# Pair weights in 128 loads of two blocks instead of 40 of up to eight

## The chip, the cores and the metric

The kernel runs on one core of one Trainium2 chip. Its time is the device time of one execution in microseconds (us), the median over runs. A core has five engines that run side by side and meet at semaphores: TensorE (PE: matmul; its weight loads are PEld), VectorE (DVE), ScalarE (ACT), GpSimd (POOL) and SyncE (SP). SP computes nothing here: it issues transfers, strictly in the order of its program, and 16 DMA engines carry them out.

## The reference

For 1024 samples, 32 categorical fields are looked up in 32 tables of 64-wide rows. Every one of the 496 field pairs has a 64 x 64 weight matrix, and a sample's pair value is a bilinear form of its two embeddings. The 496 values and 16 dense inputs go through a small network.

```
e = stack([tbl_f[ids[:, f]] for f in range(32)], axis=1)        # 1024 x 32 x 64
z = einsum('bne,hne,bnh->bn', e[:, ROW], kernel, e[:, COL])     # 1024 x 496
h = concatenate([z, dense_ctx], axis=1)                         # 1024 x 512
h = relu(h @ W_top1 + b_top1)
h = relu(h @ W_top2 + b_top2)
y = h @ W_top3
```

## The kernel before

**Chunks, quads and units.** The batch goes through in four chunks of 256 samples. The 32 fields are eight quads of four fields. POOL gathers the embeddings, one indirect transfer for a field and 128 samples (line 384), eight for a quad and chunk. When a quad's eight have landed, PE transposes them (line 601) and DVE copies them into `emb` (line 505). Then the pairs of that quad with itself and with all earlier quads follow as units. An "inner" unit holds the pairs within the quad, a "fields" unit multiplies by weights that stand still on PE, and a "batch" unit has the samples standing (line 618) and is summed along rows by ACT (line 443), a few by DVE (line 561) or POOL (line 402). PE makes a unit (lines 618, 633) in one of three PSUM buffers `bil`, DVE multiplies it with the other embedding (lines 517, 526, 533 to 537), and PE later sums the products of inner and fields units into `z_ps` with a selector matrix (line 653, `reduce_batch`). At a chunk's end the row sums are added (line 670), and the network (lines 680, 685, 690) of the chunk runs among the units of the next; that of the last chunk runs at the end (lines 716, 740, 748).

**Dense inputs.** The 16 dense inputs have no stage of their own. They are written as rows into the spare half of the tile `inner`: two transfers of 1 KB for each quad and chunk (`place_dense`, line 350). The reduction of that quad's inner unit carries them into `z_ps`, so it waits for them on PE: `dense_placed[n % IN_RING]`. Quads are numbered on over the chunks, n = 0 to 31, and `inner` is a ring of four, so quad 4 takes over the place of quad 0 and waits until that has been reduced.

**Pair weights.** All weights stay in SBUF in `k_sb`: 256 blocks of 64 x 128, of which 128 lie on partitions 0 to 63 and 128 on 64 to 127. They are loaded once, in the first chunk, in quad order: quad k needs 4k + 2 blocks a side. `load_k(k)` cuts them into pieces of K_DMA blocks, two transfers (one a side) for a piece, all counted on `k_loaded[k]`; PE waits for the full count ahead of the first unit of quad k.

**The order on SP.** It is written out by hand, and it is what the change touches: the ids; the weights of quad 0; identity and selector; dense rows of quads 0 to 3; the weights of quads 1 to 3; those of quads 4 to 7, each behind a wait until DVE has copied quad k - 4; the network's weights and biases (lines 364 to 368, 1.5 MB); and only then the dense rows of quads 4 to 31.

```
for k in range(1, 4):
    load_k(k)
for k in range(4, QUADS):
    sp.wait_ge(emb_kept, k - 3)
    load_k(k)
sp.dma_start(w1_sb[:, :, :], ...)          # then w2, w3, b1, b2
for n in range(IN_RING, NQUAD):
    place_dense(n)
```

Of the kernel before, what the change touches and what calls it, by code (L numbers as in the profile page):

```python
# [91 lines left out]
SEL_WIDTH = 30 + 32  # L92

EMB_RING = COUPLES + 4
K_DMA = 8


def emb_at(q, c):
# [159 lines left out]
def interaction_tower(nc, ids, tables, dense_rows, k_blocks, w1, b1, w2, b2, w3, ident, selector, y):  # L258
    ctx = ExitStack()
    with ctx:  # L260
# [70 lines left out]
        def _(sp):  # L331
            sp.dma_start(ids_sb[:, :, :], ids.rearrange("(p t) f -> p t f", p=P)).then_inc(ids_loaded, 16)

            def load_k(k):
                for first in range(2 * k * k, 2 * (k + 1) * (k + 1), K_DMA):
                    last = min(first + K_DMA, 2 * (k + 1) * (k + 1))
                    for s in range(2):
                        sp.dma_start(k_sb[s * EMBED:(s + 1) * EMBED, first:last, :].rearrange("p n h -> p (n h)"),
                                     k_blocks[:, (s * 2 * NPART + first) * P:(s * 2 * NPART + last) * P])\
                          .then_inc(k_loaded[k], 16)  # L340
# [243 lines left out]
        def _(pe):  # L584
# [21 lines left out]
            def bilinear(u):  # L606
                q, (kind, part, t) = u // NU, UNITS[u % NU]
                k, m, c = PARTS[part]
                if kind == "inner":
                    if q == 0:  # L610
                        pe.wait_ge(k_loaded[k], 32 * -(-(4 * k + 2) // K_DMA))
                    pe.wait_ge(emb_kept, q * QUADS + k + 1)
# [192 lines left out]
```

## Time and profile before

| what | us |
|---|---|
| median of three runs | 429.27 (428.91 to 429.29) |
| span of the profiled execution, first to last instruction | 426.9 |
| median less that span (start and end of an execution) | 2.4 |
| PE busy | 382.8 (90%) |
| DVE busy | 331.9 (78%) |
| ACT busy | 324.5 (76%) |
| POOL busy | 282.3 (66%) |

The profiled execution's own time is not listed beside its span; it is taken as the span and the 2.4 us that the median of the runs lies above it. Busy shares are means over the whole span: the first 48 us, in which tables and weights come in, look quite unlike the rest, so the rows below are cut by stage. Busy PE is not PE at its peak, since the ends of matmuls are modelled. The granted clock of TensorE is 1.00 in all stages.

### The profile page before, as it was taken

How to read it: one execution, taken by the hardware profiler on the slowest of the kernel's cores; microseconds unless marked ns; L12 is line 12 of the kernel's file. 1: busy time of each engine (PE TensorE's matmuls, PEld its weight loads, DVE VectorE, ACT ScalarE, POOL GpSimd, SP SyncE). 2: the span in 40 equal slices, each digit the busy share in tenths (PEclk: the TensorE clock that was granted, in tenths of full speed). 3: DMA queues.
4: the chain of work that ended last, by engine and by line, in shares of the span. 5: the costliest groups of instructions: out<-in, count | busy, mean ns of one | idle time of the engine just before them, and what ended most of it. 6: DMA issues, size and time to landing. Idle time of an engine off the chain costs nothing.

```text
span 426.9 us, 9631 instructions
## 1 busy us (share of the span) xinstructions
PE 382.8 (90%) x2912; PEld 220.4 (52%) x2912; DVE 331.9 (78%) x360; ACT 324.5 (76%) x2626; POOL 282.3 (66%) x336
## 2 busy tenths in 40 slices
PE   0234899999989999999989999999989999999997
PEld 0113345454554656455655656455655656455656
DVE  1022999999988767999889767999889767999831
ACT  1000499999993999999953999999953999995731
POOL 5777777777774777667777877787777876063200
PEclk9999999999999999999999999999999999999999
DMA  4777893111110111101111111111111010000000
GB/s 119 147 169 158 198 262 83 29 26 30 26 29 12 24 29 27 28 12 24 22 29 29 20 26 30 26 20 25 21 30 27 20 28 15 2 2 1 2 2 0
DMA packets 13637, 19.29 MB, mean 45 GB/s; under 512 B 5584, under 2 KB 6928, under 8 KB 13584
## 3 DMA queue, kind: packets, MB, share of 16 engines
q1 hardware_dynamic: 5392, 10.27, 10.3%
q0 software_dynamic: 8192, 8.40, 9.8%
q8 instruction: 23, 0.38, 0.4%
q14 instruction: 30, 0.25, 0.2%
HBM read 18.65 MB, written 0.00 MB: 44 GB/s over the span
## 4 chain that ended last, share of the span: by engine, by line
PE 73%; ACT 9%; DVE 6%; POOL 5%; issue 4%; DMA 2%; DVEq 0%
PE bil L633 29%; PE bil L618 16%; PE z_ps L653 15%; ACT rows_prod L443 9%; POOL gathered L384 5%; PE side_ps L680 5%; PE side_ps L685 3%; DVE prod L526 2%; PE bil L601 2%; DMA gathered<-in_tbl,ids_sb 1%; PE bil L716 1%; DVE rows_prod L517 1%; PE z_ps L670 1%; PE bil L740 1%; DVE prod L533 1%
## 5 line engine op out<-in xcount | busy, mean ns | idle before, releaser
L443 ACT ACTIVATE rows_prod<-rows_prod 128x64 f32<-128x64 f32 x1296 | 309.6, 244 | 70.7 <-DVE rows_prod L517 70.5
L384 POOL DMA_INDIRECT gathered<-in_tbl,ids_sb x256 | 242.4, 947 | 79.4 <-issue 75.1
L443 ACT ACTIVATION_READ_ACCUMULATOR rows_prod<-rows_prod 128x1 f32 x1296 | 246.8, 190 | 0.0
L526 DVE TENSOR_TENSOR prod<-bil,emb 128x1024 f32<-128x1024 f32 x128 | 153.0, 1217 | 38.1 <-PE bil L633 37.7
L633 PE MATMUL bil<-emb,k_sb 64*128 64x256 f32 x1280 | 167.4, 393 | 6.9 <-DVE emb L505 5.3
L633 PEld LDWEIGHTS bil<-emb,k_sb 64*128 64x128 f32 x1280 | 119.9, 190 | 73.2 <-issue 29.3
L517 DVE TENSOR_TENSOR rows_prod<-bil,gathered 128x1024 f32<-128x1024 f32 x96 | 114.5, 1215 | 2.9 <-PE bil L618 2.6
L618 PE MATMUL bil<-k_sb,emb 64*128 64x512 f32 x384 | 96.4, 602 | 0.0
L653 PE MATMUL z_ps<-prod,sel_sb 128*32 128x512 f32 x576 | 82.5, 602 | 0.0
L402 POOL TENSOR_TENSOR rows_prod<-rows_prod 128x512 f32<-128x512 f32 (+4 forms) x60 | 36.4, 607 | 42.9 <-DVE rows_prod L517 39.0
L618 PEld LDWEIGHTS bil<-k_sb,emb 64*128 64x128 f32 x384 | 34.4, 187 | 23.7 <-DVE prod L526 12.5
L601 PE MATMUL bil<-ident_sb,gathered 64*128 64x64 f32 x256 | 15.2, 241 | 33.8 <-DMA gathered<-in_tbl,ids_sb 33.8
L505 DVE COPY emb<-bil 128x512 f32<-128x512 f32 x32 | 21.8, 681 | 28.8 <-PE bil L601 28.7
L601 PEld LDWEIGHTS bil<-ident_sb,gathered 64*128 64x128 f32 x256 | 11.5, 145 | 54.7 <-issue 34.9
L653 PEld LDWEIGHTS z_ps<-prod,sel_sb 128*32 128x32 f32 x576 | 13.8, 108 | 36.8 <-issue 19.5
L533 DVE TENSOR_TENSOR prod<-bil,emb 128x512 f32<-128x512 f32 x32 | 21.8, 683 | 8.2 <-PE bil L633 8.2
L653 PE MATMUL z_ps<-inner,sel_sb 128*32 128x512 f32 x64 | 25.2, 605 | 0.0
L680 PE MATMUL side_ps<-z_sb,w_sb 128*128 128x256 f32 x96 | 22.3, 386 | 0.0
L453 ACT ACTIVATE z_sb<-z_ps 128x512 f32<-128x512 f32 x8 | 4.7, 592 | 21.5 <-PE z_ps L670 20.2
L680 PEld LDWEIGHTS side_ps<-z_sb,w_sb 128*128 128x128 f32 x96 | 17.7, 190 | 5.4 <-issue 3.3
L535 DVE TENSOR_TENSOR inner<-bil,emb 64x256 f32<-64x256 f32 x32 | 13.7, 428 | 0.4
L537 DVE TENSOR_TENSOR inner<-bil,emb 64x256 f32<-64x256 f32 x32 | 13.3, 417 | 0.4
(33 smaller groups left out, 80.4 us busy)
## 6 DMA issues: line engine op xcount, KB each, us to landing
k_sb<-in_k_blocks SPq DMA_DIRECT2D x24, 256.0 KB, 4.9
gathered<-in_tbl,ids_sb POOLq DMA_INDIRECT x256, 2.5
k_sb<-in_k_blocks SPq DMA_DIRECT2D x8, 192.0 KB, 5.8
inner<-in_dense_rows SPq DMA_DIRECT2D x64, 1.0 KB
w_sb<-in_w SPq DMA_DIRECT2D x1, 1024.0 KB
k_sb<-in_k_blocks SPq DMA_DIRECT2D x8, 64.0 KB, 4.6
w_sb<-in_w SPq DMA_DIRECT2D x1, 512.0 KB
ids_sb<-in_ids SPq DMA_DIRECT2D x1, 128.0 KB, 2.1
```

Source lines behind the costliest of these rows:

```text
L384: pool.indirect_dma_start(gathered[:, q % 2, t, field * EMBED:(field + 1) * EMBED], None, tables[field], bass.IndirectOffsetOnAxis(ap=ids_ ...
L402: pool.tensor_tensor(rows[:, :, 0:width], rows[:, :, 0:width], rows[:, :, width:2 * width], ALU.add)\
L443: last = act.activation(row, row, ACT.Copy, accum_out=z_rows[:, t, half, col:col + 1])
L505: dve.tensor_copy(out, banks).then_inc(emb_kept, 1)
L517: dve.tensor_tensor(rows_prod[:, v % ROWS_RING, :, :].rearrange("p (j x) h -> p j (x h)", j=2), x_y[:, :, :], row.to_broadcast([P, 2, BANK ...
L526: dve.tensor_tensor(out, x_y[:, :, :], both.to_broadcast([P, 2, BANK]), ALU.mult)\
L533: dve.tensor_tensor(out[:, 0, :].rearrange("p (j b) -> p j b", j=2), x_y[:, :, 0:CHUNK], emb[:, a:a + 1, :].to_broadcast([P, 2, CHUNK]), A ...
L601: last = pe.transpose(bil[BANKS_OF["quad", n]][:, s, at:at + EMBED], gathered[rows, q % 2, t, (2 * k + c) * P:(2 * k + c + 1) * P], ident_ ...
L618: last = pe.matmul(out[:, s, :], emb[rows, emb_at(q, m), t * P:(t + 1) * P], k_sb[rows, 2 * part:2 * part + 4, :].rearrange("p n h -> p (n ...
L633: last = pe.matmul(out[:, s, i * CHUNK:(i + 1) * CHUNK], k_sb[rows, n, :], emb[rows, emb_at(q, j), :], start=True, stop=True)
L653: last = pe.matmul(z_ps[32 * col:32 * (col + 1), :], sel_sb[:, 30 - r:62 - r], moving, start=r == 0, stop=bank == 0 and r == 30, tile_posi ...
L680: last = pe.matmul(bank[:, j * CHUNK:(j + 1) * CHUNK], w1_sb[:, g, n * P:(n + 1) * P], z_sb[:, g, :], start=g == 0, stop=g == GROUPS - 1)
```

## The change

A piece of weights is two blocks instead of eight: 64 partitions x 1024 bytes, 64 KB, instead of up to 64 x 4096 bytes, 256 KB. The bytes, their places and the order in which they come stay. The count that PE waits for is worked out from the same constant (line 611), so it goes up with the number of transfers.

```
-K_DMA = 8
+K_DMA = 2
```

The lines that read the constant:

```
for first in range(2 * k * k, 2 * (k + 1) * (k + 1), K_DMA):
    last = min(first + K_DMA, 2 * (k + 1) * (k + 1))
    for s in range(2):
        sp.dma_start(k_sb[s * EMBED:(s + 1) * EMBED, first:last, :]..., k_blocks[...]).then_inc(k_loaded[k], 16)
...
pe.wait_ge(k_loaded[k], 32 * -(-(4 * k + 2) // K_DMA))
```

Only SP's program is another. Ahead of the place where the network's weights are issued, it read before, for quads 6 and 7 (`64x1024` is a transfer of 64 partitions and 1024 elements, 256 KB):

```order
L338 DMA k_sb<-in_k_blocks 64x1024 [waits emb_kept]
L338 DMA k_sb<-in_k_blocks 64x1024 x5
L338 DMA k_sb<-in_k_blocks 64x256 x2
L338 DMA k_sb<-in_k_blocks 64x1024 [waits emb_kept]
L338 DMA k_sb<-in_k_blocks 64x1024 x5
L338 DMA k_sb<-in_k_blocks 64x768 x2
L364 DMA w_sb<-in_w 128x4x512
L365 DMA w_sb<-in_w 128x4x256
L366 DMA w_sb<-in_w 128x2
L367 DMA b_sb<-in_b 128x4
L368 DMA b_sb<-in_b 128x2
L350 DMA inner<-in_dense_rows 1x256 [waits batch_reduced]
```

From the first load of quad 1 on it now reads:

```order
L338 DMA k_sb<-in_k_blocks 64x256 x30
L338 DMA k_sb<-in_k_blocks 64x256 [waits emb_kept]
L338 DMA k_sb<-in_k_blocks 64x256 x17
L338 DMA k_sb<-in_k_blocks 64x256 [waits emb_kept]
L338 DMA k_sb<-in_k_blocks 64x256 x21
L338 DMA k_sb<-in_k_blocks 64x256 [waits emb_kept]
L338 DMA k_sb<-in_k_blocks 64x256 x25
L338 DMA k_sb<-in_k_blocks 64x256 [waits emb_kept]
L338 DMA k_sb<-in_k_blocks 64x256 x29
L364 DMA w_sb<-in_w 128x4x512
L365 DMA w_sb<-in_w 128x4x256
L350 DMA inner<-in_dense_rows 1x256 [waits batch_reduced]
```

Between the dense rows of quad 3 and the network's first weight there stood 38 issues and now stand 126; all that follows has moved back by 88 issues. The two loads of quad 0 were of two blocks before and are as they were.

PE's program is the same in both. In the first chunk, behind the first units of quad 4, it reads (`dense_placed0` is the semaphore of quads 0, 4, 8 and so on; `k_loaded5` counts the weights of quad 5):

```order
L653 MATMUL z_ps<-prod,sel_sb 32x512 [waits unit_multiplied]
L653 MATMUL z_ps<-inner,sel_sb 32x512 [waits dense_placed0]
L653 MATMUL z_ps<-prod,sel_sb 32x512 x2
L601 MATMUL bil<-ident_sb,gathered 128x64 [waits unit_multiplied,quad_gathered5]
L601 MATMUL bil<-ident_sb,gathered 128x64 x7
L633 MATMUL bil<-emb,k_sb 128x256 [waits unit_multiplied]
L633 MATMUL bil<-emb,k_sb 128x256 x3
L618 MATMUL bil<-k_sb,emb 128x512 [waits unit_multiplied]
L618 MATMUL bil<-k_sb,emb 128x512
L633 MATMUL bil<-emb,k_sb 128x256 [waits emb_kept,k_loaded5]
```

Nothing has moved here: the wait for the dense rows of quad 4 stands ahead of the first use of the weights of quad 5, and everything else of PE stands behind it.

## Rows read from the trace of the kernel before

**Rows 1.** The page: span, and busy us, share and instructions by engine.

```profile
span 426.9 us, 9631 instructions
PE 382.8 (90%) x2912; PEld 220.4 (52%) x2912; DVE 331.9 (78%) x360; ACT 324.5 (76%) x2626; POOL 282.3 (66%) x336
```

**Rows 2.** Stretches: window, length, busy us by engine (instructions), clock, DMA share, GB/s.

```profile
0.00:20.00 20.00, 0.94 (x10) 0.81 (x12) 2.09 (x3) 1.28 (x1) 13.09 (x18) 1.00 0.61 137
20.00:48.00 28.00, 12.90 (x80) 7.64 (x80) 11.35 (x16) 0.00 (x0) 21.29 (x23) 1.00 0.77 171
...
68.20:129.40 61.20, 59.21 (x474) 31.12 (x473) 58.85 (x64) 61.12 (x509) 46.36 (x49) 1.00 0.14 28
129.40:225.00 95.60, 94.19 (x734) 54.69 (x738) 81.39 (x89) 83.73 (x681) 67.72 (x81) 1.00 0.12 23
```

**Rows 3.** The chain of waits from 44 to 130 us: start, us, what.

```profile
48.51 38.32 ACT rows_prod L443 x320
```

**Rows 4.** Weight loads on SP, whole span and 8.3 to 9.6 us: issue ns min/median/max.

```profile
L338 SPq DMA_DIRECT2D k_sb<-in_k_blocks x40: 465/597/612, 1.2 to 54.3; - x40
...
L338 SPq DMA_DIRECT2D k_sb<-in_k_blocks x3: 596/597/597, 7.8 to 9.0; - x3
```

**Rows 5.** DMA issues from 8.3 to 9.6 us: count, KB each, us to landing.

```profile
k_sb<-in_k_blocks SPq DMA_DIRECT2D x1, 256.0 KB, 4.8
k_sb<-in_k_blocks SPq DMA_DIRECT2D x2, 64.0 KB, 4.6
```

**Rows 6.** SP in order of time: start, us of all, line, transfer, count.

```profile
5.97 0.47 SPq L338 DMA_DIRECT2D k_sb<-in_k_blocks  x1
...
49.88 4.98 SPq L338 DMA_DIRECT2D k_sb<-in_k_blocks  x8
54.90 0.60 SPq L364 DMA_DIRECT2D w_sb<-in_w  x1
...
57.92 2.10 SPq L350 DMA_DIRECT2D inner<-in_dense_rows  x3
```

**Rows 7.** SP's waits of the whole span (total us, times, longest); DVE's fourth copy.

```profile
SPq L338 <- DVE emb L505: 25.4, 4, 7.4
...
49.16 0.69 DVE L505 COPY emb<-bil 128x512 f32<-128x512 f32 x1 [0.68 <-PE bil L601]
```

**Rows 8.** The first two weight loads (64 KB each): us from issue to landing.

```profile
DMA to landing us min/median/max: 2.2/2.3/2.3
```

**Rows 9.** PE in order of time at quad 4 (in brackets: idle before).

```profile
57.84 0.46 PE L601 MATMUL bil<-ident_sb,gathered 64*128 64x64 f32 x8 [0.69 <-DMA gathered<-in_tbl,ids_sb]
...
67.71 0.59 PE L618 MATMUL bil<-k_sb,emb 64*128 64x512 f32 x2
68.23 0.62 PE L653 MATMUL z_ps<-prod,sel_sb 128*32 128x512 f32 x1
68.24 0.62 PE L653 MATMUL z_ps<-inner,sel_sb 128*32 128x512 f32 x1
```

**Rows 10.** Stretches as in group 2, for DMA share and GB/s.

```profile
6.00:8.00 2.00, 0.00 (x0) 0.00 (x0) 0.00 (x0) 0.00 (x0) 1.69 (x2) 1.00 0.38 108
...
58.00:60.00 2.00, 2.00 (x22) 1.42 (x22) 1.77 (x3) 2.00 (x19) 1.39 (x3) 1.00 1.04 225
60.80:66.00 5.20, 5.20 (x38) 1.98 (x35) 4.75 (x7) 5.20 (x45) 3.94 (x5) 1.00 1.09 331
66.00:66.50 0.50, 0.50 (x6) 0.26 (x4) 0.50 (x1) 0.50 (x6) 0.50 (x1) 1.00 0.45 90
66.50:67.00 0.50, 0.50 (x6) 0.12 (x2) 0.50 (x2) 0.50 (x6) 0.29 (x1) 1.00 0.04 4
```

**Rows 11.** The page's DMA issues: the network's two large weights (count, KB each).

```profile
w_sb<-in_w SPq DMA_DIRECT2D x1, 1024.0 KB
...
w_sb<-in_w SPq DMA_DIRECT2D x1, 512.0 KB
```

**Rows 12.** PE in order of time: chunk 1's quad 4, network pieces, ends of chunks.

```profile
129.37 1.08 PE L670 MATMUL z_ps<-ident_sb,z_rows 128*32 128x128 f32 x32
...
161.36 0.62 PE L653 MATMUL z_ps<-inner,sel_sb 128*32 128x512 f32 x1
...
165.49 3.72 PE L685 MATMUL side_ps<-h_sb,w_sb 128*128 128x256 f32 x16
...
209.37 1.05 PE L690 MATMUL side_ps<-w_sb,h_sb 128*128 128x1 f32 x8
...
224.88 1.06 PE L670 MATMUL z_ps<-ident_sb,z_rows 128*32 128x128 f32 x32
```

**Rows 13.** PE in order of time, behind an idle stretch and in full run.

```profile
38.34 0.69 PE L601 MATMUL bil<-ident_sb,gathered 64*128 64x64 f32 x8 [7.04 <-DMA gathered<-in_tbl,ids_sb]
38.82 4.25 PE L633 MATMUL bil<-emb,k_sb 64*128 64x256 f32 x24
...
69.23 0.46 PE L601 MATMUL bil<-ident_sb,gathered 64*128 64x64 f32 x8
...
71.41 3.03 PE L633 MATMUL bil<-emb,k_sb 64*128 64x256 f32 x24
```

**Rows 14.** Quad 0: its last gather, PE's wait; gathers of all (us to landing).

```profile
12.05 0.95 POOL L384 DMA_INDIRECT gathered<-in_tbl,ids_sb  x1 [0.30 <-issue]
...
18.18 0.69 PE L601 MATMUL bil<-ident_sb,gathered 64*128 64x64 f32 x8 [18.18 <-DMA gathered<-in_tbl,ids_sb]
...
gathered<-in_tbl,ids_sb POOLq DMA_INDIRECT x256, 2.5
```

## The prediction

> **What bounds the kernel now.** I read the page first, then the stretches, then the chain of waits, then SP in order of time. PE is busy 90% of the span [rows 1], but not evenly: 0.94 of the first 20 us and 12.90 of the next 28, against 59.21 of 61.20 from 68.2 to 129.4 and 94.19 of 95.60 in the second chunk [rows 2]. The start waits for gathers; the rest of the first chunk is tight on three engines (PE 59.21, DVE 58.85, ACT 61.12 of 61.20 [rows 2]), and from 48.5 to 86.8 the chain runs along ACT's row sums [rows 3]; later chunks are PE's. So a delay of PE after 48 us is hardly got back. The change adds work to SP alone, which computes nothing, and the question is whether any of the things that SP delivers comes late. Three kinds pass through it in the first chunk: weights of quads, the network's weights, and the dense rows from quad 4 on, last in line.
>
> **The issue of a load.** A load takes SP 597 ns whatever its size: the 40 have a median of 597 [rows 4], and the two of 64 KB issued between 8.3 and 9.6 us [rows 5] are among three of 596 to 597 [rows 4]. From start to start it is more: eight from 49.88 to the network's first weight at 54.90 take 5.02 us [rows 6], of which the first, behind a wait, was short (465 to 472 ns [rows 4, 6], with the gap 0.51), so 4.51 / 7 = 0.64 for the others. Before, 38 loads from 5.97 to 54.90 took 48.93 us, of which 25.4 were waits for DVE's copies in four places [rows 6, 7]: SP had time to spare. Now 126 loads stand there. Issued without a break they take 0.51 + 125 x 0.64 = 80.5 us and end at 5.97 + 80.5 = 86.5, 31.6 us later than 54.90. The four waits are past by the time SP comes to them: the fourth, in front of quad 7's 30 loads at 86.5 - 30 x 0.64 = 67.3, is for a copy that ended at 49.16 + 0.69 = 49.85 [rows 7].
>
> **The weights themselves are in time.** Quad 4's are issued by 5.97 + 48 x 0.64 = 36.7 and land some 2.3 us later [rows 8], at 39; quad 4 was transposed only at 57.84 [rows 9]. Those of quads 5 to 7 are first used behind the stall of the next paragraph, by when all have landed (86.5 + 2.3 = 88.8). I cost them at nothing; the cover is the 19 us from 39 to 57.84 for quad 4. Nor does the data pace matter: 64 KB at the 225 GB/s of the stretch full of weight loads [rows 10] is 0.29 us, under half of 0.64.
>
> **What is late: the dense rows of quad 4.** Before, SP issued them at 57.92 [rows 6], behind 1.57 MB of network weights (1024 and 512 KB [rows 11]), and the queue ran dry at about 66.3: 331 GB/s until 66.0, then a share of 0.45 for half a us and 0.04 after [rows 10]. PE used them at 68.24, with no idle time of its own ahead of it [rows 9]. The slack was about 2 us. Now:
> - the network's first weight is issued at 86.5;
> - data begin to move 1.5 us behind an issue: the load issued at 5.97 fills with the gathers 0.38 of the 2 us from 6 to 8 [rows 10], 0.76 us, of which gathers, at the share of 0.14 that they have later almost alone [rows 2], make 0.28; so it moved for about 0.5 us, from 7.5 on. That gives 88.0;
> - 1.57 MB at 331 GB/s less the 28 that the gathers move [rows 2, 10] take 5.2 us: 93.2;
> - small tensors, dense rows and their signal 0.5 us, since the queue was empty that soon [rows 10]; the bounds are 0 and 2.2, from 66.0 to PE's use at 68.24. That gives 93.7.
>
> PE takes its program in order, so all of its work stands behind this wait from 68.24, or from some us earlier if the start gets quicker, to 93.7. DVE drains the three buffers and stops, ACT sums its five waiting units and stops, POOL gathers on and gains nothing, as its later waits are for units of PE. Dense rows of quads 5 to 7 follow within a us and their reductions come later, so there is one stall, not four.
>
> **What is given back.** From 68.24 to the end there were 426.9 - 68.24 = 358.7 us. Behind the stall ACT has no backlog, and the same units in chunk 1, where ACT has room, took 224.88 - 161.36 = 63.52, less 3.72 and 1.05 for two pieces of the network that chunk 0 lacks, so 58.7, against 129.37 - 68.24 = 61.1 in chunk 0 [rows 9, 12]: 2.4 us at most. DVE, 96% busy there, allows less than that; I take 1.5 (bounds 0 and 2.4). Against it stands a slow restart of PE. The granted clock reads 1.00 in every stretch [rows 2], yet behind 7.04 us of idleness eight transposes took 0.69 instead of 0.46 us and 24 matmuls 4.25 instead of 3.03 [rows 13], as at the lower of PE's two levels, 1.2 instead of 2.4 GHz. That is 1.5 us, and the work behind the stall is of the same kind: 1.5 (bounds 0 and 2). The two cancel.
>
> **Sum.** Span 93.7 + 358.7 - 1.5 + 1.5 = 452.4, and with the 2.4 us around the span, by which the median of the runs exceeds it, 454.8 against 429.3: slower by 25.5 us, 6%.
>
> **Bounds of the unshown.** A row of 126 loads without a break is not in the trace. At the cheapest load that it shows, 465 ns [rows 4] and 0.04 gap, they end at 5.97 + 63.6 = 69.6, the stall at 76.8, and the time is 437.9. At the dearest, 612, with the gap 0.65: 88.0, and 456.3. I take 0.64, since it is what loads of this size cost. Below nothing would need a pace at which there is no stall, which is the second rival.
>
> **Rivals.**
> 1. *Loads in a row get cheaper* (as above, 437.9). For it: the loads of 465 to 472 ns. Against: these are the ones that SP begins afresh with, the first and those behind a wait, and there are no such waits any more. Chance 0.05.
> 2. *Dense rows arrive in time, and the start gets faster.* Loads of 64 KB crowd the gathers less. Quad 0's last gather was issued at 12.05 and PE went on at 18.18, 6.1 us later, while gathers of all kinds take 2.5 in the middle [rows 14]; the weights are now spread at 64 KB in 0.64 us, 102 GB/s, where 225 were moved. Up to 3.6 us come back at the gathers of quads 0 to 2, and the time would be 425.7. In the forecast this gain is swallowed, because the stall ends when SP says so, whenever it begins. The point from which it decides: dense rows there at 68.24 - 3.6 = 64.6, so loads ended at 57.4, so 0.41 us for each; no load of the trace was that cheap. The Trainium skill ("DMA: Bandwidth & Descriptors", "Issuing engines are not separate DMA queues") says that a sequencer's time to start a DMA is usually small beside the DMA itself, by which this rival would win. The rows bear that out for 256 KB (1.17 us at 225 GB/s against 0.64) and turn it round for 64 KB (0.29 against 0.64). Chance 0.05, of which 0.02 with gains too small to be told from nothing.
> 3. *Small transfers don't overlap enough, and data set the pace.* The first two landed after 2.2 to 2.3 us [rows 8]; without the 1.5 us of starting up each holds the queue at most 0.75 us. At that pace the 126 end at 5.97 + 94.5 = 100.5 instead of 86.5, and the time is 468.8. Against: those two were issued 0.6 us apart and the second landed no later after its issue than the first. The skill, same page, under "Measured (HBM→SBUF, 128 partitions, SWDGE, issued from GpSimd)", gives 0.95 us for 64 KB and asks for at least 1 MiB; with 0.95 a load, an estimate from that page, the loads would end at 125.7 and the time be 494. Here the loads come from SP on 64 partitions, and no run so far shows their pace alone. Chance 0.05.
>
> **How the numbers follow.** The forecast has 0.85; its own range is 449 to 460, from T of 91 to 97 and 2 us either way for restart and backlog. Rival 1 lies below and rival 3 above, so the range for 8 in 10 is 446 to 462. What the runs can tell from no change is about 0.2%, 0.9 us. Faster 0.03, same 0.02, slower 0.95.
>
> **What would show it.** In the changed trace: SP's weight loads from 6.0 to about 86.5 without a gap, 0.64 from one to the next; network weights issued there; PE idle from 64 to 68 until about 93.7, at line 653 on `inner`, released by the transfer of dense rows; no wait for weights; quad 0 ready at about 15 instead of 18.2; the distance from the end of the stall to the last instruction 358 to 360 us. Wrong would be: loads under 0.55 apart, a PE idle time elsewhere (a unit's weights), dense rows that overtake the network's weights (T near 89, time near 450), or a chunk 0 that makes up more than 2 us.

## The result, and the profile after

The changed kernel takes 458.0 us (median of four runs, 457.46 to 458.56) against 429.28 before: ratio 1.0674, 95% interval 1.0659 to 1.0689. It is slower by 28.7 us, where 25.5 were forecast. The profiled execution took 458.31, of which 456.5 are its span and 1.8 lie around it.

The page, its span and its engines, answering to [rows 1]:

```profile
span 456.5 us, 9719 instructions
PE 387.4 (85%) x2912; PEld 222.8 (49%) x2912; DVE 332.0 (73%) x360; ACT 324.9 (71%) x2626; POOL 281.6 (62%) x336
```

The 88 added instructions are the 88 added issues. PE's busy time rose by 4.6 us (382.8 to 387.4) and that of its weight loads by 2.4; the other engines' is the same within 0.7 us. The rest of the 29.6 us of span is idle time of PE. Who PE waited for, longest first (total us, times, longest):

```profile
PE bil L601 <- DMA gathered<-in_tbl,ids_sb: 29.6, 4, 14.7
PE z_ps L653 <- DMA inner<-in_dense_rows: 29.3, 1, 29.3
PE bil L633 <- DVE emb L505: 5.4, 5, 1.4
```

The second row is new: one wait of 29.3 us at line 653, for dense rows. None of PE's waits is for weights. SP in order of time shows why they are late (start, us of all, line, transfer, count), against [rows 6]:

```profile
5.99 82.94 SPq L338 DMA_DIRECT2D k_sb<-in_k_blocks  x126
88.97 0.60 SPq L364 DMA_DIRECT2D w_sb<-in_w  x1
...
92.07 15.63 SPq L350 DMA_DIRECT2D inner<-in_dense_rows  x12
```

SP issues weights without a wait from 5.99 to 88.97, and the dense rows of quad 4, which it issued at 57.92 before, at 92.07. The chain of waits runs accordingly along SP: its last pieces ahead of PE are

```profile
88.33 0.60 SPq L338
88.93 0.04 issue
88.97 0.60 SPq L364
...
92.07 0.29 SPq L350
...
92.41 4.38 DMA inner<-in_dense_rows
96.79 0.04 issue
96.83 1.93 PE z_ps L653 x6
```

and the page has by engine

```profile
PE 73%; SPq 19%; issue 3%; DVE 3%; DMA 1%; ACT 0%; DVEq 0%
```

SP had no share of the chain before. PE in order of time at the same place, against [rows 9]:

```profile
66.50 1.04 PE L653 MATMUL z_ps<-prod,sel_sb 128*32 128x512 f32 x2
96.83 1.06 PE L653 MATMUL z_ps<-inner,sel_sb 128*32 128x512 f32 x1 [29.29 <-DMA inner<-in_dense_rows]
...
98.69 0.69 PE L601 MATMUL bil<-ident_sb,gathered 64*128 64x64 f32 x8
99.17 1.89 PE L633 MATMUL bil<-emb,k_sb 64*128 64x256 f32 x8
100.90 1.02 PE L618 MATMUL bil<-k_sb,emb 64*128 64x512 f32 x4
```

PE came to the wait 1.7 us earlier than before (66.50 against 68.23) and left it at 96.83, 28.6 us later than the 68.24 of before. That is the loss. From there the span goes on for 456.5 - 96.83 = 359.7 us, where it had 358.7. (Quad 0 was 3.5 us early, and of that 1.7 is left at the wait: the granted clock was 0.50 from 46.2 to 49.6 in this execution. In the run `dense_before_w` below, whose program is the same up to here and whose clock there reads 1.00, PE does this work at 65.07, 3.2 us earlier than before. The stall swallows the one as the other.)

The stretches around the stall (window, length, busy us of PE, PEld, DVE, ACT, POOL with instructions, granted clock, DMA share, GB/s):

```profile
66.50:75.00 8.50, 1.04 (x4) 0.13 (x2) 2.16 (x2) 8.50 (x73) 6.37 (x8) 0.71 0.48 125
75.00:96.83 21.83, 0.00 (x0) 0.00 (x0) 0.00 (x0) 8.88 (x75) 16.34 (x19) 0.50 0.60 171
96.83:99.20 2.37, 2.37 (x16) 0.70 (x16) 0.00 (x0) 0.00 (x0) 1.88 (x2) 0.50 0.14 28
99.20:101.80 2.60, 2.60 (x18) 1.81 (x16) 1.37 (x2) 0.00 (x0) 1.89 (x2) 0.69 0.14 26
101.80:106.00 4.20, 3.87 (x34) 2.65 (x30) 4.17 (x7) 0.00 (x0) 3.27 (x4) 1.00 0.14 28
```

DVE does its last two units (2.16 us) and stops, ACT sums what it has for 17.4 us and stops, POOL gathers on. The clock column is a mean over each row: the 0.71 is 1.00 until 70.1, behind PE's last work at 67.5, and 0.50 after it; the 0.69 is 0.50 until 100.8 and 1.00 from there. So PE restarts at 96.83 at the lower of its two levels, 1.2 GHz.

### The profile page after: what moved, and what is told of

It reads as the page before. It is cut to its first block, busy times and chain, and to the rows that moved or that the text cites. A ratio compares the mean times of both kernels' runs of the same rounds, so it can differ in the third digit from the quotient of the medians.

```text
span 456.5 us, 9719 instructions
## 1 busy us (share of the span) xinstructions
PE 387.4 (85%) x2912; PEld 222.8 (49%) x2912; DVE 332.0 (73%) x360; ACT 324.9 (71%) x2626; POOL 281.6 (62%) x336
## 4 chain that ended last, share of the span: by engine, by line
PE 73%; SPq 19%; issue 3%; DVE 3%; DMA 1%; ACT 0%; DVEq 0%
PE bil L633 29%; SPq L338 17%; PE bil L618 16%; PE z_ps L653 15%; PE side_ps L680 5%; PE side_ps L685 2%; PE bil L601 2%; PE bil L716 1%; DVE prod L526 1%; DMA inner<-in_dense_rows 1%; PE z_ps L670 1%; PE bil L740 1%; PE side_ps L690 1%; DVE emb L505 1%; SPq L350 1%
## 5 line engine op out<-in xcount | busy, mean ns | idle before, releaser
L618 PE MATMUL bil<-k_sb,emb 64*128 64x512 f32 x384 | 98.0, 610 | 0.0
L653 PE MATMUL z_ps<-prod,sel_sb 128*32 128x512 f32 x576 | 84.4, 605 | 0.0
L653 PE MATMUL z_ps<-inner,sel_sb 128*32 128x512 f32 x64 | 26.1, 619 | 29.3 <-DMA inner<-in_dense_rows 29.3
L601 PE MATMUL bil<-ident_sb,gathered 64*128 64x64 f32 x256 | 15.3, 243 | 29.6 <-DMA gathered<-in_tbl,ids_sb 29.6
L653 PEld LDWEIGHTS z_ps<-inner,sel_sb 128*32 128x32 f32 x64 | 3.4, 109 | 30.2 <-DMA inner<-in_dense_rows 30.2
L535 DVE TENSOR_TENSOR inner<-bil,emb 64x256 f32<-64x256 f32 x32 | 13.7, 428 | 0.4
```

What stands on the lines that cost most here:

```text
L601: last = pe.transpose(bil[BANKS_OF["quad", n]][:, s, at:at + EMBED], gathered[rows, q % 2, t, (2 * k + c) * P:(2 * k + c + 1) * P], ident_ ...
L618: last = pe.matmul(out[:, s, :], emb[rows, emb_at(q, m), t * P:(t + 1) * P], k_sb[rows, 2 * part:2 * part + 4, :].rearrange("p n h -> p (n ...
L653: last = pe.matmul(z_ps[32 * col:32 * (col + 1), :], sel_sb[:, 30 - r:62 - r], moving, start=r == 0, stop=bank == 0 and r == 30, tile_posi ...
```

## The experiments

Two theories stood against each other. One: an issue costs SP 0.64 us whatever its size, so 88 more of them put the dense rows, last in SP's line, behind PE's need, and that is all. The other: transfers of 1 KB a partition are slow by themselves. A third, that issues cost by bytes, was priced too.

**The dense rows moved out of the line**, pieces of two blocks as in the change:

```
 for k in range(4, QUADS):
     sp.wait_ge(emb_kept, k - 3)
+    if k >= 6:
+        place_dense(2 * k - 8)
+        place_dense(2 * k - 7)
     load_k(k)
...
-for n in range(IN_RING, NQUAD):
+for n in range(2 * IN_RING, NQUAD):
```

> Pieces of two blocks as in the change, but SP issues the dense rows of quads 4 and 5 ahead of the weights of quad 6, and those of quads 6 and 7 ahead of the weights of quad 7. Theory: the whole loss comes from dense rows queued behind 126 issues and the network's weights, so the 29.3 us stall of PE at line 653 goes; the faster gathers at the start, which brought PE to that place 1.7 us sooner (66.5 against 68.24), now count: 425.5 to 428.5 us, faster than before by 0.2 to 0.9%. Rival, small transfers are slow by themselves: the weights become the wait and the time stays above 440. Rival, the gain at the start is taken back by ACT's row sums: 429 within 1.

Measured: 425.74 us, ratio to before 0.9916 (0.9897 to 0.9934). The stall is gone, and the kernel is faster than both. Quads are ready on PE as follows (transposes of quads 0, 2 and 5; line 604 is line 601 of the others):

```profile
14.68 0.69 PE L604 MATMUL bil<-ident_sb,gathered 64*128 64x64 f32 x8 [14.68 <-DMA gathered<-in_tbl,ids_sb]
...
34.66 0.69 PE L604 MATMUL bil<-ident_sb,gathered 64*128 64x64 f32 x8 [6.72 <-DMA gathered<-in_tbl,ids_sb]
...
65.73 0.46 PE L604 MATMUL bil<-ident_sb,gathered 64*128 64x64 f32 x8
```

Quad 0 is there 3.5 us sooner than at 18.18 [rows 14], quad 2 3.7 sooner than at 38.34, quad 5 3.5 sooner than at 69.23 [rows 13], and the end 3.6. So the small pieces are not slow, they even help: the gain at the gathers, which the stall swallowed in the change, goes through to the end in full. The gathers themselves show it. Those issued from 5 to 30 us landed as follows, first before, then in the change:

```profile
DMA to landing us min/median/max: 2.3/4.6/6.3
```

```profile
DMA to landing us min/median/max: 2.5/2.6/2.7
```

**The number of issues as a dose.** Pieces of four, three and one block, nothing else changed:

```
-K_DMA = 2
+K_DMA = 4      # then 3, then 1
```

> Pieces of four blocks (128 KB), order as before: 72 loads, 70 of them behind quad 0. Theory, 0.64 us for each issue whatever its size: SP waits for the copy of quad 3 near 46.5, issues quad 7's 16 loads until about 57, then the network's weights; dense rows are there 7.9 us after the last load, at about 65, just ahead of PE's use at 66.5 to 68: 426 to 430 us. Rival, the time of an issue goes by bytes: the same, since SP then has even more room. Rival, loss goes with smallness of the pieces and not with a queue: half of the change's loss or so, 440 to 445.

> Pieces of three blocks (96 KB, the last of some quads smaller), order as before: 88 loads behind quad 0. Theory: they end near 6.0 + 88 x 0.65 = 63.2, dense rows are there 7.9 us later at 71.1, and from there it is 361.5 us to the end as in the change (359.7 to the last instruction and 1.8 around): 432.6, 431 to 434. Rival, issue by bytes: no stall, 426 to 429. Rival, smallness itself: between the kernels of four and of two blocks in proportion to the pieces, about 443.

> Pieces of one block (32 KB, 512 bytes a partition): 254 loads behind quad 0. Theory, 0.64 to 0.66 us an issue whatever the size: loads end at 168 to 174, dense rows 7.9 us later, 361.5 us from there: 537 to 544 us; a first shorter stall at quad 4's weights near 58 to 71 is swallowed by it. Rival, issue by bytes: as many bytes in as much time, 458 or less. Rival, issue partly by bytes: half way, about 500.

Measured: four blocks 426.53 us (0.994, 0.9918 to 0.9962); three blocks 433.38 (1.0106, 1.0079 to 1.0132); one block 539.45 in its single run. With three and with one block PE waits for the same thing at the same place; first the three-block kernel, then the one-block kernel (us in total, times, longest):

```profile
PE z_ps L653 <- DMA inner<-in_dense_rows: 4.3, 1, 4.3
```

```profile
PE z_ps L653 <- DMA inner<-in_dense_rows: 95.0, 1, 95.0
PE bil L601 <- DMA gathered<-in_tbl,ids_sb: 29.2, 4, 14.8
PE bil L633 <- DMA k_sb<-in_k_blocks: 13.4, 1, 13.4
```

| blocks in a piece | loads behind quad 0 | network's weights issued | PE goes on | from there to the last instruction |
|---|---|---|---|---|
| 3 | 88 | 63.29 | 71.57 | 359.9 |
| 2 | 126 | 88.97 | 96.83 | 359.7 |
| 1 | 252 | 170.48 | 177.88 | 359.8 |

(The expectation says 254 for one block; four of the 256 stand at the start, so it is 252.) Per load that is 163.23 / 252 = 0.648 us with 32 KB and 82.98 / 126 = 0.659 with 64 KB: the price goes by the issue and not by bytes. (All these loads have 64 partitions. The dense rows have one, and eight of them took SP 0.24 to 0.29 us each in the change; what the number of partitions does to the price of a load was not tried.) Behind the stall the program needs the same 359.8 us, within 0.1, whether it lasted 4.3 or 95. With one block the weights of quad 4 are late too, by 13.4 us, but that wait ends at 70.98, ahead of the larger one, and moves only its start: its end is set by SP. Three blocks take 433.4, not the 443 of a loss that goes by smallness; four are at the edge: PE's weight load waits 0.5 us for the dense rows, which are used at 66.80.

**Two engines that issue.** All 128 transfers of 64 KB stay, but ACT, idle until 45 us, issues those of partitions 64 to 127:

```
-for s in range(2):
+for s in range(1):
     sp.dma_start(k_sb[s * EMBED:(s + 1) * EMBED, first:last, :]...
...
+# on ACT, ahead of its first sum: for all k and pieces
+act.dma_start(k_sb[EMBED:P, first:last, :]..., k_blocks[:, (2 * NPART + first) * P:...]).then_inc(k_loaded[k], 16)
```

> Pieces of two blocks, all 128 transfers as in the change, but those for partitions 64 to 127 are issued by ACT at its start (64 issues, no waits), those for partitions 0 to 63 by SP as before. ACT is idle until 45 us in both kernels. Theory, the loss is the time of issue on one engine: SP has 63 loads, ends quad 7's near 56 and dense rows are there near 64, so no stall: 425 to 429 us; ACT ends its 64 issues at about 42. Rival, 64 KB transfers are slow as transfers: the stall stays, above 445. Rival, two issuing engines share one place where descriptors are made, so that each issue takes twice as long: SP and ACT end near 86, stall and time as in the change, about 458.

Measured: 425.83 us (0.9927, 0.9903 to 0.995). ACT's issues and SP's, in order of time:

```profile
0.75 42.08 ACTq L473 DMA_DIRECT2D k_sb<-in_k_blocks  x64
...
6.02 50.52 SPq L338 DMA_DIRECT2D k_sb<-in_k_blocks  x63
56.58 0.61 SPq L364 DMA_DIRECT2D w_sb<-in_w  x1
```

64 issues take ACT 42.08 us, 0.66 each, at the same time as SP's at their usual price (median 597 ns). The same small transfers, twice as dense in time while both issue, cost nothing. It is the time of one engine's issues that the change ran out of.

**The network's weights out of the line.** The dense rows of quads 4 to 7 directly ahead of the network's weights, all 126 loads still in front:

```
+for n in range(IN_RING, 2 * IN_RING):
+    place_dense(n)
 sp.dma_start(w1_sb[:, :, :], ...)
...
-for n in range(IN_RING, NQUAD):
+for n in range(2 * IN_RING, NQUAD):
```

> The change with one step undone: dense rows of quads 4 to 7 directly ahead of the network's weights instead of behind them, all 126 loads still in front. Theory: the 7.9 us between the last load's end and PE's start fall to the landing of a small transfer, about 2.5 us with its two issues, so the stall ends near 91.5 and the time is 452.5 to 454. Rival, the network's 1.5 MB don't hold the dense rows up: 457 to 458.

Measured: 451.76 us (1.051, 1.0486 to 1.0534), a little below the 452.5 to 454 that were expected. PE goes on 1.7 us behind the first dense issue (88.39):

```profile
90.13 1.06 PE L655 MATMUL z_ps<-inner,sel_sb 128*32 128x512 f32 x1 [24.02 <-DMA inner<-in_dense_rows]
```

From the end of the loads to PE's start it was 7.86 us in the change and is 1.74 now. So 6.1 us of the change's stall are the network's weights in front of the dense rows: 3.1 for SP to issue the five tensors (88.97 to 92.07), and 3.0 more in the queue. (The stall ends 6.7 us sooner, 90.13 against 96.83; the other 0.6 is that the loads ended at 88.39 in this execution.) The rest is the loads. The rival that the network's weights don't hold the rows up falls. From 90.13 to the last instruction it is 360.2 us.

**Controls: pieces of eight and of four blocks with the dense rows ahead.** The same edit as in the first experiment, and

```
-K_DMA = 2
+K_DMA = 8      # then 4
```

> Control: pieces of eight blocks as before, with only the order of the dense rows of quads 4 to 7 moved ahead of the weights of quads 6 and 7. Theory: before the change nobody waited for dense rows, so moving them changes nothing: 429.3 within 0.9 us. Rival, they were already on the edge (about 2 us of slack) and a gather or PE profits: up to 2 us faster, which would then be no gain of the small pieces in the kernel with both.

> Pieces of four blocks with the dense rows moved ahead. Theory: gathers are crowded less by smaller pieces, so the start is between those of eight and of two blocks: 426 to 429 us, 0 to 1 us slower than pieces of two blocks with the same order. Rival, the start gains nothing that reaches the end: all three orders with dense rows ahead at 429.3 within 0.9.

Measured: four blocks 426.2 us (0.992, 0.9902 to 0.9938), as expected. Eight blocks 431.47 (1.0045, 1.0026 to 1.0064; twelve runs from 429.1 to 433.0): the expectation of no change missed. This says at least that the gain of the first experiment is not one of the order. The profiled execution, 429.1, is the fastest of the twelve and does not show the loss, so two more executions were profiled:

> The control with pieces of eight blocks and dense rows ahead once more, for a profile of another execution, since its median came out 0.45% above the kernel before while the execution profiled so far (429.1) did not. Theory: moving the dense rows puts the bursts of quad 6 and 7's weights 7 to 9 us later, beside the gathers of quads 4 and 5, and in an execution of 431 or more PE waits longer for those gathers, between 50 and 75 us. Rival: it waits for quad 7's weights near 100. Rival: nothing differs up to the end of chunk 0 and the time is added later.

> The same control a third time, with the same expectations: an execution near 429 would have its waits for gathers as in the first profile, one of 431 or more would have them 2 us longer between 50 and 75 us.

They took 431.64 and 429.22. Transposes of quads 4 and 5, first in the execution of 429.1, then in that of 431.64:

```profile
58.31 0.46 PE L604 MATMUL bil<-ident_sb,gathered 64*128 64x64 f32 x8 [1.85 <-DMA gathered<-in_tbl,ids_sb]
...
69.70 0.46 PE L604 MATMUL bil<-ident_sb,gathered 64*128 64x64 f32 x8
```

```profile
59.84 0.46 PE L604 MATMUL bil<-ident_sb,gathered 64*128 64x64 f32 x8 [3.47 <-DMA gathered<-in_tbl,ids_sb]
...
72.77 0.46 PE L604 MATMUL bil<-ident_sb,gathered 64*128 64x64 f32 x8
```

And two stretches of that execution behind the wait, columns as above, the granted clock ahead of the last two:

```profile
59.80:62.00 2.20, 2.16 (x16) 1.32 (x18) 0.98 (x2) 2.20 (x21) 1.59 (x3) 0.69 1.05 225
62.00:64.00 2.00, 2.00 (x12) 1.58 (x10) 1.52 (x2) 2.00 (x18) 1.70 (x2) 0.50 1.01 209
```

In the third, 429.22, the wait is 2.25 us. Where the wait for quad 4's gathers was 3.47 us, the granted clock went to 0.50, and from quad 4's to quad 5's transposes it took 12.9 instead of 11.4 us. The later gathers and the lower clock make 1.5 us each, 3.1 by quad 5. For this one execution that is shown. For the twelve it is argued, and their mean granted clocks fit: 0.998 and 0.999 in the two below 429.5 us, 0.992 in all four above 432.5. What delays the gathers is open: quad 6's weights now come beside them in a burst, issued from 48.5 to 54, but they do so in all three executions.

## Why the prediction was right where it was, and where it missed

**The place, the sign and the price of an issue** held (0.65 to 0.66 us measured, 0.64 forecast). Weights were not waited for, the dense rows of quad 4 were, there was one stall and not four, quad 0 was ready at 14.72 (about 15 forecast), and PE came to the wait between 64 and 68. Moved dense rows, a second issuer and fewer issues each take the stall away, and each prices the loads as the forecast did, within 0.02 us. The time lies in the range, 3.2 us above the number. (The forecast's own range should by its terms begin at 450 and not at 449: 91 + 358.7 + 2.4 - 2.) Four terms of the sum were off:

| term | forecast | measured |
|---|---|---|
| weights issued by | 86.5 | 88.97 |
| from there to PE's start | 7.2 | 7.86 |
| from there to the last instruction | 358.7 | 359.7 |
| around the span | 2.4 | 1.8 |

- *Loads without a break* was too smooth. Most are 0.64 us apart, but four places between 42 and 81 us cost 2.5 us together: three long issues (1845, 1228 and 884 ns) and a gap of 0.41 at 48.4, ahead of a load of the usual length. The bound for the dearest load was taken from 612 ns, the longest load that the trace of before showed.
- *Small tensors, dense rows and their signal, 0.5 us* was too short: the network's weights end near 95.6 and PE starts at 96.83. The bound of 2.2 held it.
- *What is given back and the slow restart cancel* was off in both halves. From the end of the stall to the first batch unit it took 100.90 - 96.83 = 4.07 us, against 70.45 - 68.24 = 2.21 for the same work before: the restart cost 1.9 us, not 1.5. From there to the chunk's end (159.06, where the row sums are added) it took 58.2 against 58.9, so only 0.8 us came back, not 1.5. The low level was rightly read from slow matmuls: behind the stall, at a granted clock of 0.50, eight transposes again take 0.69 us, as at 38.34 before [rows 13]. The clock of 1.00 that the rows give there, and that the text ahead of the prediction gives for all stages, was not a measurement: the records of the granted clock begin at 41.7 us in that trace, and the column shows 1.00 where there are none. Later chunks give nothing more: from the end of chunk 0 to that of chunk 1 it is 95.5 us in both ([rows 12] for before). The ends of chunks 0 and 1 in the changed kernel:

```profile
159.06 1.06 PE L670 MATMUL z_ps<-ident_sb,z_rows 128*32 128x128 f32 x32
...
254.55 1.05 PE L670 MATMUL z_ps<-ident_sb,z_rows 128*32 128x128 f32 x32
```

- *2.4 us around the span* compared a profiled execution with the median of others. The runs of before that came with the experiments list both, and there it is 1.8, so the profiled execution of before had taken some 428.7.

**The rivals.** Loads in a row did not get cheaper (0.65 each), so the first falls. The second, no stall and a faster start at 425.7, is what the kernel does as soon as the line is shortened: 425.74. Its price was right and its condition was not met. The sentence of the Trainium skill that was weighed there ("DMA: Bandwidth & Descriptors", "Issuing engines are not separate DMA queues") says that the sequencer's time to start a DMA is usually small beside the DMA itself. Against the 2.3 us from issue to landing that the page of the change gives for a load of 64 KB, the traces agree, with 0.65. But in a row of loads that overlap, what counts is how often one can follow another, and there they disagree for 64 KB: 0.65 us of issue beside at most 0.33 of data, since two issuers put through two such transfers each 0.66 us. The third, transfers that don't overlap enough, falls with the same run: at 0.75 us of the queue for each, two could not go through in 0.66. With it falls the 494 us that was estimated from the Trainium skill's 0.95 us for 64 KB ("DMA: Bandwidth & Descriptors", "Measured (HBM→SBUF, 128 partitions, SWDGE, issued from GpSimd)"). Those transfers came from GpSimd on 128 partitions, these from SP on 64.

## What to carry to other kernels

Count issues, not bytes, on the engine that issues transfers, and look at who is last in its line: cutting transfers into smaller ones may be free for the data and still starve a 1 KB row at the end of the queue. If small pieces are wanted (here they brought 3.6 us at the start), put the small, urgent transfers ahead of the large ones, or give half of the issues to an engine that is idle at that time. And in this kernel a stall of PE, which takes its program in order and is the bound of the later chunks, was not earned back: 359.7 to 360.2 us followed it, whether it had lasted 4, 24, 29 or 95.

## What the hardware showed that was not expected

**Long issues beside loads of instruction code.** The three long ones of the change lie each beside a packet of instruction code. The longest, in DMA queues (queue, kind, packets, MB, share) and SP's issues (count, ns min/median/max) from 42.9 to 44.5 us:

```profile
q8 instruction: 1, 0.02, 6.1%
...
L338 SPq DMA_DIRECT2D k_sb<-in_k_blocks x2: 596/1220/1845, 42.3 to 43.0; - x2
```

The others, at 63.70 and 81.00, have such packets at 63.6 and 81.0. In the kernel with dense rows ahead, three long issues (1266, 1702 and 1042 ns at 42.33, 61.78 and 83.94) again have one within 0.3 us. With one block of weights, so with twice as many loads, there are two such (1208 and 1623 ns). Seven of these eight lie beside a packet of 16 KB (queue q8), and no such packet that came while SP was issuing loads in these three kernels is without one. Of the packets of 8 KB (q14), that at 81.0 has a long issue and those at 49.23, 50.67 and 65.93 in the change have none. No run tells what joins them, and one long issue of before (1308 ns, a dense row near 58.2) has no packet beside it, at a time when the queue was full (share 1.04 [rows 10]).

**A wait of some us on PE can cost twice**, as the execution of 431.64 shows: 1.6 us more of waiting than in that of 429.1, and 1.5 more at the lower clock, which was granted from 60.6 to 64.0.
